# Moving the store of one row of flags ahead of a loop of copies on ScalarE's queue

## The chip, the cores and the metric

The kernel runs on one core of a Trainium2 chip. The metric is the device time in microseconds (us), from three timed runs; lower is better. One more execution was recorded by the hardware profiler, and all rows below are from it.

## What is computed

Four graph layers on 100,000 nodes of 128 features and 25,000 edges `src -> dst`, with `dst` sorted. Each layer normalises the rows, applies ReLU, gathers the rows of the edges, transforms them, sums them by segment and adds the sums to `x`:

```python
edge_index = jnp.stack([src, dst])
h = jnp.maximum(_layernorm(x, axis=-1), 0.0)
x = x + _L0_gnn_ref(h, src, dst, edge_weight, ...)   # weighted messages, summed by src
h = jnp.maximum(_layernorm(x, axis=-1), 0.0)
x = x + _L1_gnn_ref(h, edge_index, edge_type_8, ...) # attention with 4 heads, summed by dst
h = jnp.maximum(_layernorm(x, axis=-1), 0.0)
x = x + _L2_gnn_ref(h, edge_index, ...)              # hypergraph: by dst, then by src
h = jnp.maximum(_layernorm(x, axis=-1), 0.0)
x = x + _L3_gnn_ref(h, node_vec1, node_vec1_n2, src, dst, ...)  # tensor product, summed by dst
```

## The kernel before

**Stages.** Each of five engines has an instruction stream of its own, written by hand and synchronised by semaphores: SyncE (SP), GpSimd (POOL), TensorE (PE), ScalarE (ACT) and VectorE (DVE). The program has eight stages. `stage_end(eng, n)` is a barrier: an engine raises the semaphore `stage` by one and waits for `5 * n` (L279 to L282), so no engine enters stage 2 before all five have ended stage 1.

**Groups.** The edges are padded to 196 tiles of 128, and `GROUP = 4` tiles make a group, so that there are `NG = 49` groups. Buffers of a group lie in a ring of `UNROLL = 4`.

**Stage 1** prepares the edges and copies the node table. Two strands matter here.

The first strand is the **dense copy** of `x` into the working table: 71 chunks of 704 KB are loaded by SP into five buffers (L457), biases and three columns are added (`dense_chunk`, L391 to L398), and the chunks are stored by SP (L462). POOL does the additions for the first 25 chunks, VectorE those for the last 46 (`dense_rest`, L1429), the last of them followed by the 32 rows that are left over (L1437 to L1440).

The second strand is **the order by `src`**. VectorE sorts the keys with TensorE's help (`sort`, L1529). `unpack` (L1350) then gives the edges' indices `idx["e_s"]` and raises `e_ready`. With these, POOL gathers the 64-byte records of the edges in the new order, four indirect DMAs to a group, 196 in all (`gathers("BY_SRC", ...)`, L606, issued at L567). ScalarE copies each group out of the ring into `rec_s` and raises `R["taken"]` (`keep_records`, L992 to L998, whose copies the profile puts at L995). After the sort VectorE does `dense_rest`, and only then works out, with the neighbours' keys in `prevl` and `nextl`, the row of flags that says where `src` repeats; its program is:

```python
sort(key_f, meanwhile)
dve.wait_ge(keys_stored, 48)
unpack(idx["e_s"], 3)

dense_rest()
dve.wait_ge(keys_in, 64)
run_flags(keyl, prevl, nextl, "src")
targets(idx["add_s"])
dve.wait_ge(R["taken"], 2 * NG)
```

`run_flags` raises `flags_ready` at L1374: to 1 for the `dst` flags, to 2 for the clipped ones and to 3 for the `src` flags. ScalarE's `store_flags(which, n)` (L1024) waits for `flags_ready` to be `n` and issues the store of 98 KB (L1027). The stored flags are read by SP in stage 2 (L493).

POOL's gathers run ahead of ScalarE's copies by the ring's four groups and no further. For group `g` of 4 and up POOL waits at L561, with `free = R["taken"]` and `done_before = NG`:

```python
pool.wait_ge(free, G.g + (done_before - UNROLL + 1))
```

Since `dst` is sorted, the gather by `dst` is left out and `R["taken"]` stands at `NG` before the gather by `src` begins (L1007).

**Stages 2 to 8** are the four layers. In each, POOL issues indirect gathers of rows (L567) or indirect adds into the table (L581), and the other engines work on the rows: stage 2 (`GCN`) from 572.5 us, stage 3 (`GAT`) from 1190 us, stage 4 (softmax over the segments, no work of POOL's) from 1690 us, stage 5 (`GATSUM`) from 1773 us, stage 6 (`HYP`) from 2143 us, stage 7 (`HYPSUM`) from 2402 us and stage 8 (`TP`) from 3032 us.

Of the kernel before, what the change touches and what calls it, by code (L numbers as in the profile page):

```python
# [136 lines left out]
def for_groups(eng, body, order=None):  # L137


    for g in range(UNROLL):  # L140
        start = order.off if order else 0
        body(group(g))
        steady = order.off - start if order else 0
    first = order.off if order else 0
    with eng.Fori(1, NG // UNROLL) as i:
        if order:
            order.base = i * (UNROLL * steady) - UNROLL * steady
            order.off = first
        for place in range(UNROLL):
            body(Group(i, place))  # L150
        if order:
            assert order.off == first + UNROLL * steady, (order.off, first, steady)
    if order:
        order.base, order.off = 0, first + (NG // UNROLL - 1) * UNROLL * steady
    assert NG % UNROLL == 1
    body(group(NG - 1))


def build_gnn(nc, x, src, dst, edge_attr_4, edge_attr_8, edge_weight, node_vec1, node_vec1_n2,
# [15 lines left out]
    with ctx:  # L175
# [108 lines left out]
        def of_rows(name):  # L284
            return recs_in if name == "BY_DST" else rows_in
# [82 lines left out]
        def cols4(tile, G, width=4):  # L368
            return tile[:, bass.ds(G.g * width, width)] if not isinstance(G.g, int) else tile[:, G.g * width:(G.g + 1) * width]
# [596 lines left out]
        def _(act):  # L966
# [25 lines left out]
            def keep_records(name, to, n):  # L992
                def body(G):
                    of_rows(name).wait(act, name, G)
                    S_.copy(cols4(to, G, 4 * n).rearrange("p (t c) -> p t c", c=n),  # L995
                           rows_r[G.place][:, 0:4 * REC].rearrange("p (t c) -> p t c", c=REC)[:, :, 0:n]
                           ).then_inc(R["taken"], 1)
                for_groups(act, body)  # L998
# [10 lines left out]
            def exchange_keys(which, n_keys, n_done):  # L1009

                act.wait_ge(keys_ready, n_keys)
                k = keys_dram[which]
                act.dma_start(k[1:EP + 1].rearrange("(q f) -> q f", f=F), keyl).then_inc(keys_stored, 16)
                act.dma_start(k[0:1].unsqueeze(0), edge_mark[0:1, 0:1]).then_inc(keys_stored, 16)
                act.dma_start(k[EP + 1:EP + 2].unsqueeze(0), edge_mark[0:1, 1:2]).then_inc(keys_stored, 16)
                act.wait_ge(keys_stored, 48 * n_done)

            def neighbours(which, n):
                k = keys_dram[which]
                act.dma_start(prevl, k[0:EP].rearrange("(q f) -> q f", f=F)).then_inc(keys_in, 16)  # L1020
                act.dma_start(nextl, k[2:EP + 2].rearrange("(q f) -> q f", f=F)).then_inc(keys_in, 16)
                act.wait_ge(keys_in, 32 * n)

            def store_flags(which, n):  # L1024

                act.wait_ge(flags_ready, n)
                act.dma_start(flags_dram[which].rearrange("(q f) -> q f", f=F), same[which]).then_inc(flags_stored, 16)  # L1027
# [8 lines left out]
            act.wait_ge(recs_stored, 16)  # L1036
            exchange_keys("src", 3, 2)
            neighbours("src", 2)
            keep_records("BY_SRC", rec_s, 4)
            act.wait_ge(R["taken"], 2 * NG)  # L1040
            store_flags("src", 3)
            act.wait_ge(flags_stored, 48)
            stage_end(act, 1)

# [809 lines left out]
```

## Time and profile before

| | us |
|---|---|
| median of 3 runs | 3658.36 |
| lowest and highest | 3658.29 and 3664.91 |
| time of the profiled execution | 3658.36 |
| its span, first to last instruction | 3656.2 |
| busy in the span: POOL | 2667.2 |
| PE | 1827.7 |
| DVE | 1501.0 |
| ACT | 968.7 |
| mean granted TensorE clock | 0.644 of full |

The profiled execution's time is the median. Its span lies 2.16 us under it. Busy time is that of instructions; waits, and DMA issues of SP and ACT, are not in it.

### The profile page before, as it was taken

To read this page: it belongs to the slowest core of one execution; us is meant where nothing else is said; L and a number is where in the kernel's file an instruction comes from. 1 tells how busy PE (TensorE), PEld (TensorE's weight loads), DVE (VectorE), ACT (ScalarE), POOL (GpSimd) and SP (SyncE) were. 2 spreads that over 40 slices of the span, in tenths; PEclk is the share of its full clock that TensorE was granted. 3 is DMA by queue.
4 is the path that set the end of the run, shared out by engine and by line. 5 is a ranking of instruction groups with operands and counts; after the bars stand their busy time and mean duration, and the time that the engine had idled before them with its cause. 6 is when DMAs were issued, how large, how long until landed. Compare 5 with 4: busy or idle time off the path is not lost.

```text
span 3656.2 us, 33805 instructions
## 1 busy us (share of the span) xinstructions
PE 1827.7 (50%) x7735; PEld 1369.5 (37%) x7735; DVE 1501.0 (41%) x4382; ACT 968.7 (26%) x2608; POOL 2667.2 (73%) x2277
## 2 busy tenths in 40 slices
PE   0010004777600699996799813466666664776000
PEld 0000003555400477775576613343343334665000
DVE  1985423555400344444533337732222225997000
ACT  0000003444300354543111125532222223554000
POOL 0726777778888777772588877768888887778887
PEclk9999998777655555555555555555555557999555
DMA  2977942335444222221355546655555555667443
GB/s 84 271 169 247 332 159 70 85 85 67 54 36 36 52 55 54 54 54 26 64 76 71 59 84 158 157 127 104 106 102 102 102 95 145 175 172 128 36 36 34
DMA packets 380200, 377.03 MB, mean 103 GB/s; under 512 B 76369, under 2 KB 307635, under 8 KB 379823
## 3 DMA queue, kind: packets, MB, share of 16 engines
q0 software_dynamic: 156800, 133.81, 27.4%
q1 hardware_dynamic: 182834, 209.37, 18.1%
q10 hardware_dynamic: 40512, 33.32, 4.0%
q14 instruction: 42, 0.34, 0.0%
q8 instruction: 12, 0.20, 0.0%
HBM read 227.20 MB, written 149.12 MB: 103 GB/s over the span
## 4 chain that ended last, share of the span: by engine, by line
POOL 35%; issue 10%; PE 3%; DMA 3%; DVE 1%; ACT 0%; POOLq 0%; ACTq 0%; DVEq 0%; SPq 0%
POOL out_dram L581 20%; POOL work L567 10%; POOL big L567 5%; DMA out_dram<-work,idx_add_d 2%; PE bank L836 1%; PE bank L835 1%; DMA out_dram<-big,idx_add_d 1%; PE bank L732 0%; DVE work L1679 0%; DVE work L1414 0%; DMA work<-out_dram,idx_src_d 0%; PE bank L891 0%; DVE work L1571 0%; DVE work L1419 0%; DMA work<-he,idx_last_s 0%
## 5 line engine op out<-in xcount | busy, mean ns | idle before, releaser
L1571 DVE TENSOR_TENSOR_SCAN work<-work,bank 128x512 f32<-128x512 f32 (+1 forms) x343 | 426.4, 1265 | 397.2 <-PE bank L732 228.6
L567 POOL DMA_INDIRECT work<-out_dram,idx_src_d x392 | 373.9, 954 | 124.2 <-issue 118.9
L581 POOL DMA_INDIRECT out_dram<-work,idx_add_d x196 | 308.4, 1574 | 152.0 <-ACT work L1134 93.2
L1056 ACT ACTIVATE work<-work 128x128 f32<-128x128 f32 x784 | 317.3, 481 | 323.3 <-DVE work L1566 229.5
L581 POOL DMA_INDIRECT out_dram<-work,idx_add_s x196 | 312.7, 1595 | 60.6 <-issue 58.8
L732 PE MATMUL bank<-ident,work 128*128 128x128 f32 x588 | 160.9, 430 | 383.5 <-ACT work L1056 200.0
L581 POOL DMA_INDIRECT out_dram<-big,idx_add_s x196 | 305.3, 1558 | 62.0 <-issue 54.0
L581 POOL DMA_INDIRECT out_dram<-big,idx_add_d x196 | 304.6, 1554 | 62.0 <-issue 54.6
L567 POOL DMA_INDIRECT work<-rec_d,idx_e_s x196 | 214.7, 1095 | 141.5 <-DVE idx_e_s L1354 82.1
L732 PEld LDWEIGHTS bank<-ident,work 128*128 128x128 f32 x588 | 113.1, 221 | 426.2 <-issue 155.4
L567 POOL DMA_INDIRECT work<-he,idx_last_s x196 | 193.9, 990 | 75.5 <-issue 59.4
L567 POOL DMA_INDIRECT big<-out_dram,idx_dst_s x196 | 189.0, 964 | 63.2 <-issue 59.4
L567 POOL DMA_INDIRECT big<-out_dram,idx_src_d x196 | 185.1, 944 | 62.0 <-issue 59.4
L775 PE MATMUL bank<-ident,work 128*128 128x128 f32 x392 | 96.3, 427 | 267.8 <-ACT work L1056 267.7
L567 POOL DMA_INDIRECT work<-out_dram,idx_dst_d x196 | 185.0, 944 | 59.7 <-issue 59.7
L1637 DVE TENSOR_TENSOR work<-work,w_K 128x1024 f32<-128x1024 f32 x49 | 60.5, 1234 | 328.5 <-DMA work<-out_dram,idx_dst_d 328.5
L1049 ACT ACTIVATE work<-work,eps_col 128x4 f32<-128x4 f32 (+1 forms) x196 | 58.4, 298 | 496.8 <-DVE work L1547 488.1
L743 PE MATMUL bank<-work 128*128 128x128 f32 x392 | 91.0, 407 | 189.0 <-ACT work L1056 115.3
L775 PEld LDWEIGHTS bank<-ident,work 128*128 128x128 f32 x392 | 77.2, 224 | 272.1 <-issue 231.8
L1771 DVE TENSOR_TENSOR big<-work,rec 128x128 f32<-128x128 f32 x196 | 70.4, 420 | 261.6 <-ACT work L1205 261.6
L1557 DVE BATCH_NORM_STATS2 work<-work 128x6 f32<-128x128 f32 x784 | 165.7, 279 | 1.7
L835 PE MATMUL bank<-negc,one 1*128 1x128 f32 x392 | 155.2, 497 | 15.9 <-DVE work L1702 15.9
(284 smaller groups left out, 4396.9 us busy)
## 6 DMA issues: line engine op xcount, KB each, us to landing
out_dram<-big SPq DMA_DIRECT2D x71, 726.0 KB, 7.9
big<-in_x_dram SPq DMA_DIRECT2D x71, 704.0 KB, 6.8
work<-flags_src SPq DMA_DIRECT2D x98, 256.0 KB, 4.0
work<-flags_dst SPq DMA_DIRECT2D x98, 256.0 KB, 3.6
edge_w<-big SPq DMA_DIRECT2D x49, 512.0 KB, 3.1
work<-edge_w ACTq DMA_DIRECT2D x49, 512.0 KB
work<-flags_clip SPq DMA_DIRECT2D x49, 256.0 KB, 4.4
he<-work SPq DMA_DIRECT2D x49, 256.0 KB, 2.6
```

The costliest lines, as they stand in the source:

```text
L567: g_.indirect_dma_start(to, None, table_ap, bass.IndirectOffsetOnAxis(ap=f[:, at_:at_ + 1], axis=0)).then_inc(of_rows(name).of(G), 16)
L581: g_.indirect_dma_start(table[:, :], bass.IndirectOffsetOnAxis(ap=of[:, at_:at_ + 1], axis=0), row, None, compute_op=ALU.add).then_inc(add ...
L732: last = T.transpose(out[:, t * P:(t + 1) * P], of[:, t * P:(t + 1) * P], ident[:, :])
L743: T.matmul(bank[G.slot][:, c], h_r[G.slot][:, c], diag_r[G.slot][:, c], start=True, stop=True)
L775: last = T.transpose(bank[2 * G.slot + t // 4][:, t % 4 * P:(t % 4 + 1) * P], h8[G.slot][:, t * P:(t + 1) * P], ident[:, :])
L835: T.matmul(o, one[0:1, :], negc1[0:1, :], start=True, stop=False)
L1049: S_.activation(s[:, 104:104 + tiles], s[:, 81:81 + 2 * tiles:2], ACT.Sqrt, bias=eps_col[:, :]).then_inc(S["dev"], 1)
L1056: last = S_.activation(h[:, t * P:(t + 1) * P], v(t), ACT.Relu, bias=stat[:, 8 + t:9 + t], scale=stat[:, t:t + 1])
L1557: done(V.bn_stats(s[:, 16 + 6 * t:22 + 6 * t], v(t)))
L1571: return V.tensor_tensor_scan(to, flag_r[G.place][rows, :], of, before if G.from_(1) else 0.0, ALU.mult, ALU.add)
L1637: done(V.tensor_tensor(t4(v8[G.slot]), r[:, :, 0:D], over(wts["K1"][:, :], W8), ALU.subtract))
L1771: return V.tensor_tensor(to[:, :, k_to:k_to + n, :], w_.broadcast_to([P, GROUP, n, MUL]), y[:, :, R_A4 + y_:R_A4 + y_ + n].unsqueeze(3).br ...
```

## The change

One call moves up by two lines in ScalarE's program: `store_flags("src", 3)`, that is its wait for `flags_ready` and its DMA issue, now stands ahead of the 49 groups' copies and not behind them. The last wait, for the three stores of flags to have landed, stays where it is.

```diff
             act.wait_ge(recs_stored, 16)
             exchange_keys("src", 3, 2)
             neighbours("src", 2)
+            store_flags("src", 3)
             keep_records("BY_SRC", rec_s, 4)
             act.wait_ge(R["taken"], 2 * NG)
-            store_flags("src", 3)
             act.wait_ge(flags_stored, 48)
             stage_end(act, 1)
```

The functions that it calls:

```python
def store_flags(which, n):
    act.wait_ge(flags_ready, n)
    act.dma_start(flags_dram[which].rearrange("(q f) -> q f", f=F), same[which]).then_inc(flags_stored, 16)
```

## Rows read from the trace of the kernel before

**Rows 1.** busy us (instructions) of PE, PEld, DVE, ACT, POOL; granted clock; DMA

```profile
319.40:497.40 178.00, 0.00 (x0) 0.00 (x0) 77.42 (x162) 6.32 (x31) 140.59 (x123) 1.00 1.01 332
515.40:569.00 53.60, 0.00 (x0) 0.00 (x0) 0.00 (x0) 2.24 (x11) 40.56 (x43) 1.00 0.08 7
...
572.50:1190.00 617.50, 300.42 (x1568) 234.68 (x1568) 236.57 (x737) 180.25 (x541) 494.28 (x392) 0.66 0.42 64
1190.00:1690.00 500.00, 433.02 (x1606) 342.62 (x1606) 213.67 (x1121) 242.88 (x580) 371.15 (x392) 0.50 0.23 53
1690.00:1773.00 83.00, 32.26 (x121) 23.67 (x120) 47.90 (x95) 8.54 (x16) 0.00 (x0) 0.50 0.08 26
...
3032.00:3656.20 624.20, 236.14 (x1764) 215.70 (x1764) 290.20 (x784) 176.50 (x491) 491.71 (x394) 0.73 0.55 105
```

**Rows 2.** whom POOL waited for, whole span: us, times, longest

```profile
POOL out_dram L581 <- ACT work L1134: 93.2, 3, 92.6
...
POOL work L567 <- SPq L281: 18.8, 2, 16.1
```

**Rows 3.** POOL in order of time: start, us, what [idle before <-releaser]

```profile
294.77 1.17 POOL L567 DMA_INDIRECT work<-rec_d,idx_e_s  x1 [82.10 <-DVE idx_e_s L1354]
...
319.47 0.94 POOL L567 DMA_INDIRECT work<-rec_d,idx_e_s  x1 [0.30 <-issue]
...
515.49 0.94 POOL L567 DMA_INDIRECT work<-rec_d,idx_e_s  x1 [0.30 <-issue]
...
567.91 0.94 POOL L567 DMA_INDIRECT work<-rec_d,idx_e_s  x1 [0.30 <-issue]
572.59 0.94 POOL L567 DMA_INDIRECT big<-out_dram,idx_dst_s  x1 [3.74 <-ACTq L281]
```

**Rows 4.** ScalarE in order of time (ACTq: a DMA issue)

```profile
306.15 1.28 ACT L995 ACT_TABLE_LOAD   x1 [216.95 <-DMA work<-rec_d,idx_e_s]
307.45 0.20 ACT L995 COPY rec_s<-work 128x16 f32<-128x16 f32 x1
...
570.32 0.20 ACT L995 COPY rec_s<-work 128x16 f32<-128x16 f32 x1 [4.68 <-DMA work<-rec_d,idx_e_s]
570.56 0.35 ACTq L1027 DMA_DIRECT2D flags_src<-work  x1
```

**Rows 5.** VectorE in order of time: end of the copy, flags

```profile
488.56 1.61 DVE L398 TENSOR_TENSOR big<-big,w_C 128x1408 f32<-128x1408 f32 x1
496.64 0.14 DVE L1437 COPY big<-wv_st 32x1 f32<-32x1 f32 x1 [6.47 <-DMA big<-in_node_vec_n_dram]
...
497.32 0.41 DVE L1374 TENSOR_TENSOR work<-work 98x256 f32<-98x256 f32 x1
```

**Rows 6.** the barrier's events on VectorE's and ScalarE's queues

```profile
L281 DVEq EVENT_SEMAPHORE  x1: 21/21/21, 571.4 to 571.4; - x1
L281 ACTq EVENT_SEMAPHORE  x1: 17/17/17, 572.3 to 572.3; - x1
```

**Rows 7.** SyncE's load issues: first and last of 22, of 41

```profile
123.36 0.39 SPq L457 DMA_DIRECT2D big<-in_x_dram  x1
...
215.60 0.39 SPq L457 DMA_DIRECT2D big<-in_x_dram  x1
...
303.27 0.39 SPq L457 DMA_DIRECT2D big<-in_x_dram  x1
...
481.86 0.38 SPq L457 DMA_DIRECT2D big<-in_x_dram  x1
```

**Rows 8.** a DMA queue from 303.2 to 481.9 us: packets, MB, share

```profile
q0 software_dynamic: 3919, 1.01, 2.8%
```

**Rows 9.** an earlier flags store: VectorE, then ScalarE's issue

```profile
240.96 0.42 DVE L1374 TENSOR_TENSOR work<-work 98x256 f32<-98x256 f32 x1
...
241.47 0.34 ACTq L1027 DMA_DIRECT2D flags_dst<-work  x1
```

**Rows 10.** the VectorE instruction that released POOL at 294.77

```profile
293.60 0.26 DVE L1354 TENSOR_SCALAR idx_e_s<-big 128x196 int32<-128x196 int32 x1
```

## The prediction, made before the changed kernel ran

> **What bounds the kernel now.** I read first the busy time by stretch, to see which engine sets the pace of each stage; then the waits of POOL, to see whether it ever waits for another; then POOL, ScalarE and VectorE in order of time through the second half of stage 1, where the change lies; last the events of the barrier.
>
> In every stage but stage 4 POOL's issue of indirect DMAs sets the pace. In stage 3 TensorE is busy for 433 of 500 us, yet POOL issues 392 gathers in it, each of 0.94 us with 0.3 us to the next, 1.248 us from one to the other (worked out below), and 392 x 1.248 = 489 us. Stage 2's 392 instructions are 196 gathers and 196 adds in 617.5 us, so that an add costs some 1.9 us, (617.5 - 196 x 1.248) / 196 [rows 1]. From the barrier of stage 1 to the end POOL has two long waits: 92.6 us through stage 4 and 16.1 us ahead of stage 7 [rows 2]. So what stage 1 gains or loses is passed on whole: all five engines leave it together, and POOL's work is then the same number of instructions.
>
> Within stage 1, POOL begins the gathers of records at 294.77 us and issues the last at 567.91 us [rows 3]. ScalarE copies that group at 570.32 us, issues the store of the flags at 570.56 us [rows 4], and POOL's first gather of stage 2 follows at 572.59 us [rows 3]. The chain that ends the stage is thus POOL's 196 gathers, then a landing, then the flags' store. VectorE is far from it: its dense copy ends at 490.17 us (488.56 + 1.61), the left-over rows land at 496.64 us, and the `src` flags are complete at 497.32 + 0.41 = 497.73 us [rows 5]. That is 190 us after ScalarE's first copy at 307.45 us [rows 4].
>
> **The change part by part.**
>
> *The wait, moved up.* ScalarE now waits for `flags_ready` to be 3 before its first copy of a group. VectorE raises it at about 497.7 us, so ScalarE stands from the moment the neighbours' keys are loaded, some 190 us. Behind it on its queue are the 49 copies, and for them waits POOL: with `R["taken"]` at 49 it may issue groups 0 to 3, sixteen gathers, and stops ahead of the seventeenth, which before was issued at 319.47 us [rows 3]. VectorE does not wait for POOL or ScalarE here (its next wait for `taken` comes after the flags), and SP does not either, so there is no circle.
>
> *When the flags come.* While POOL stands, its gathers no longer share the DMA engines with the dense copy. SP's load issues give the pace of that copy: with gathers beside it 41 issues from 303.27 to 481.86 us, 4.465 us a chunk; without, 22 issues from 123.36 to 215.60 us, 4.392 us a chunk [rows 7]. Over the stretch from 319.5 to 490 us, some 38 chunks, the difference of 0.073 us gives back 2.8 us. From below it could be nothing, if the two stretches differ by chance; from above, the gathers' queue held 2.8% of the DMA engines' time [rows 8], which is 4.8 us of 171. I take 2.8, the like-for-like pace. The flags then come at 494.9 us. In sentences of their own: the Trainium skill, in "DMA: Bandwidth & Descriptors", section "Issuing engines are not separate DMA queues", says that transfers started from any engine run on the same 16 DMA engines and interleave. By that rule the whole share of the gathers' queue comes back, and the sum would be 2 us lower; by the pace of the rows it is the sum here.
>
> *From the flags to POOL.* An earlier store of flags was issued 0.09 us after VectorE had them (241.47 against 240.96 + 0.42) [rows 9]. The issue takes 0.35 us, the table load ahead of the first copy 1.28 us and the copy 0.20 us [rows 4]; these 1.9 us now lie on the path. POOL's wake from another engine's semaphore was 0.91 us (294.77 against 293.60 + 0.26) [rows 3, 10]; the bound below is 0.3 us, its plain gap between two gathers. The seventeenth gather is at 494.9 + 0.1 + 1.8 + 0.9 = 497.8 us (rounded parts: 494.93, 0.09, 0.35, 0.02, 1.28, 0.20, 0.91).
>
> *The remaining gathers.* 180 are left (123 in the stretch to 497.4 us, 14 to 515.4 and 43 to the end; the first and third counts stand in [rows 1], and 196 - 16 = 180). Before, they took from 319.47 to 567.91 us, 248.4 us for 179 steps, 1.388 us each, because many were stretched beside the dense copy. Now none runs beside it. From 515.49 to 567.91 us, with VectorE and the DMA queues quiet, 42 steps took 52.42 us, 1.248 us each [rows 3]. So 179 x 1.248 = 223.4 us, and the last is issued at 721.2 us. The four records' buffers keep it so: a group's copy comes 2.4 us after its last issue [rows 3, 4] and POOL needs it three groups, 15 us, later. The bound above is the old 1.388 us, 25 us more.
>
> *The store itself, moved.* It was on the path at the end: VectorE reached the barrier at 571.4 us and ScalarE, once the store had landed, at 572.3 us [rows 6]. With the store landed long ago, VectorE's two casts end the stage and 0.9 us is saved. Bounds: 0 and the 1.7 us from the store's issue to ScalarE's event.
>
> *The sum.* The last gather moves by 721.2 - 567.9 = 153.3 us; less 0.9 us, stage 2 begins 152.4 us later. After it nothing changes but the time. The profiled execution took 3658.36 us, which is also the median, so **3658.4 + 152.4 = 3810.8 us**, 4.2% more.
>
> *TensorE's clock* is the one thing that could alter later stages, since TensorE now idles for 235 us ahead of stage 2 and not for 85. The granted clock stood at 1.00 through the idle stretches before 569 us, at 0.66 in stage 2 and at 0.50, its lower level of 1.2 GHz, in stages 3 and 4 [rows 1]. If stage 2 ran wholly at 0.50, its 300.4 us of matmuls would take 397 us of 617; the last stage's 236.1 us at 0.73 would take 345 of 624. POOL's issue covers both. Only stage 4, 83 us with POOL idle and 32.3 us of TensorE in it, is uncovered, and it is at the lower level already, so the price is between a gain of 16 us and nothing. I take nothing.
>
> **The rivals.**
>
> *A, the store is hidden and nothing waits.* If ScalarE's wait were met before POOL needs its ring, only the 0.9 us would be left: 3657.5 us. It decides if the flags come by about 342 us: a seventeenth gather 2.9 us after them and 179 steps of 1.248 us end at 568 us, as late as before. Against it speaks 497.7 us, and the order of VectorE's program, where nothing but the dense copy stands ahead of the flags. The Trainium skill, in "DMA: Bandwidth & Descriptors", section "Rules for kernel authors", advises to issue a DMA early, compute, and wait on its semaphore late, so that the fixed cost overlaps. By that rule the change is a gain of the store's 0.9 us, to 3657.5 us; the trace agrees that the store's cost is exposed, but the data are not there early.
>
> *B, the gathers were holding the dense copy back.* To repay the pause the copy would have to save 152 us over 38 chunks, 4.0 of 4.465 us. The stretch without gathers excludes it [rows 7]. A larger repayment of 5 to 12 us is conceivable: 3799 to 3806 us.
>
> *C, the gathers stay at the old pace.* If the stretched ones are not due to the dense copy, 179 x 0.140 = 25 us more: 3836 us. For it speaks nothing but the mean; against it the even steps after 515 us.
>
> *D, the ring works one group at a time* after the pause, POOL waiting for each copy: 3 x 1.248 + 2.4 + 0.2 + 0.9 = 7.2 us a group, 45 groups, 326 us for 225: 3912 us. The ring's four buffers speak against it.
>
> *E, the clock differs in stage 4*: up to 16 us less, 3795 us.
>
> **How the numbers follow.** Forecast 0.86, with a range of its own from 3804 to 3818 (repayment 0 to 4.8 us, wake 0.3 to 1.5 us, barrier 0 to 1.7 us, a few stretched gathers); A 0.03, B 0.05, C 0.03, D 0.01, E 0.02. The range reaches a little into B and E, and so runs from 3800 to 3820. A change of 0.2%, 7.3 us, is what a measurement of this kernel can tell from none. Slower by more: 0.97; within: A's 0.03, less a hundredth for a gain that no row shows.
>
> **What would show it.** ScalarE's first copy near 496.7 us and not 307.45; in the waits of POOL a new one of some 178 us (from 319.47, where the next gather would have been, to 497.8) ahead of a gather of records, released by ScalarE's copy; the gathers after it in steps of 1.25 us to about 721 us; ScalarE's flags store issued near 495 us; the first gather of stage 2 near 725 us, released by VectorE's event; and every later stage as long as before. The prediction is wrong if POOL passes its seventeenth gather before the flags, if the flags come before 485 us, or if a stage after the first differs by over 3 us.

## The result and the profile after

| | before | after |
|---|---|---|
| median, us | 3658.32 | 3812.64 |
| lowest and highest, us | 3657.01 and 3664.91 | 3812.34 and 3817.58 |
| profiled execution, us | 3658.36 | 3815.57 |
| its span, us | 3656.2 | 3813.2 |
| POOL's first gather of stage 2, us | 572.59 | 728.12 |

The ratio is 1.0421, 95% interval 1.0404 to 1.0440: slower by 4.2%, 154.3 us between the medians. The forecast was 3811 us, the range 3800 to 3820 us.

ScalarE in order of time in the changed kernel, its first copies and its last, answers to [rows 4]:

```profile
498.74 0.34 ACTq L1027 DMA_DIRECT2D flags_src<-work  x1
499.11 1.28 ACT L995 ACT_TABLE_LOAD   x1 [409.61 <-DVE work L1374]
500.41 0.52 ACT L995 COPY rec_s<-work 128x16 f32<-128x16 f32 x4
...
726.79 0.20 ACT L995 COPY rec_s<-work 128x16 f32<-128x16 f32 x1 [4.70 <-DMA work<-rec_d,idx_e_s]
```

ScalarE stands for 409.61 us until VectorE's line 1374, the flags, and then copies four groups at once. Before, its first copy was at 307.45 us. POOL in order of time answers to [rows 3]:

```profile
293.42 1.17 POOL L567 DMA_INDIRECT work<-rec_d,idx_e_s  x1 [80.30 <-DVE idx_e_s L1354]
...
315.62 0.94 POOL L567 DMA_INDIRECT work<-rec_d,idx_e_s  x1 [0.30 <-issue]
500.88 1.16 POOL L567 DMA_INDIRECT work<-rec_d,idx_e_s  x1 [184.31 <-ACT rec_s L995]
...
724.51 0.94 POOL L567 DMA_INDIRECT work<-rec_d,idx_e_s  x1 [0.30 <-issue]
728.12 0.94 POOL L567 DMA_INDIRECT big<-out_dram,idx_dst_s  x1 [2.67 <-DVEq L281]
```

The gather at 315.62 us is the sixteenth and that at 500.88 us the seventeenth. POOL is idle for 184.31 us between them, until ScalarE's copy. The prediction had some 178 us, counted from 319.47 us: the sixteenth gather now comes 2.6 us sooner than before (318.22 us there), and the seventeenth 3.1 us later than forecast. The remaining 179 steps take 724.51 - 500.88 = 223.63 us, 1.249 us each. The stage ends sooner behind the last gather, by 728.12 - 724.51 = 3.61 us for 4.68, and what releases POOL is now VectorE's event, no longer ScalarE's. The barrier's events, as in [rows 6]:

```profile
L281 ACTq EVENT_SEMAPHORE  x1: 38/38/38, 727.0 to 727.0; - x1
L281 DVEq EVENT_SEMAPHORE  x1: 21/21/21, 727.8 to 727.8; - x1
```

VectorE's flags and what they waited for, as in [rows 5], and SyncE's load issues, as in [rows 7] (the last 37 of them begin at 321.81 us):

```profile
497.57 0.14 DVE L1437 COPY big<-wv_st 32x1 f32<-32x1 f32 x1 [5.88 <-DMA big<-in_node_vec_n_dram]
...
498.25 0.41 DVE L1374 TENSOR_TENSOR work<-work 98x256 f32<-98x256 f32 x1
```

```profile
321.81 0.39 SPq L457 DMA_DIRECT2D big<-in_x_dram  x1
...
483.83 0.38 SPq L457 DMA_DIRECT2D big<-in_x_dram  x1
```

The flags are complete at 498.66 us, as late as before (497.73), though nothing of POOL's ran beside the copy. The busy time by stretch, as in [rows 1], the later stages moved by some 155 us:

```profile
319.40:497.40 178.00, 0.00 (x0) 0.00 (x0) 76.02 (x156) 0.00 (x0) 0.00 (x0) 1.00 0.97 325
...
725.80:1343.30 617.50, 300.56 (x1568) 235.11 (x1568) 236.86 (x739) 180.44 (x542) 493.79 (x392) 0.66 0.42 64
1343.30:1843.30 500.00, 429.26 (x1588) 338.87 (x1589) 212.23 (x1108) 240.47 (x574) 373.44 (x393) 0.50 0.23 53
1843.30:1926.30 83.00, 31.68 (x126) 24.31 (x125) 47.37 (x108) 10.18 (x19) 0.00 (x0) 0.50 0.06 20
3185.30:3809.00 623.70, 235.99 (x1764) 215.84 (x1764) 290.31 (x784) 176.47 (x491) 494.76 (x396) 0.73 0.55 105
```

POOL is idle in the first stretch, where it had issued 123 gathers. In the others the busy times and granted clocks are those of before: 300.6 us of TensorE at 0.66, 429.3 us at 0.50. From stage 2's first gather to the end of the span it is 3085.1 us for 3083.6. So 155.5 us of the two spans' difference of 157.0 us come from stage 1, and 1.5 us from the seven stages behind it.

### The profile page after: what moved, and what is told of

It is laid out like the page before. It is cut to its first block, busy times and chain, and to the rows that moved or that the text cites. A ratio compares the mean times of both kernels' runs of the same rounds, so it can differ in the third digit from the quotient of the medians.

```text
span 3813.2 us, 33804 instructions
## 1 busy us (share of the span) xinstructions
PE 1827.8 (48%) x7735; PEld 1370.3 (36%) x7735; DVE 1499.0 (39%) x4382; ACT 967.9 (25%) x2608; POOL 2642.2 (69%) x2277
## 4 chain that ended last, share of the span: by engine, by line
POOL 34%; issue 9%; PE 4%; DMA 2%; DVE 1%; ACT 0%; POOLq 0%; ACTq 0%; DVEq 0%; SPq 0%
POOL out_dram L581 20%; POOL work L567 9%; POOL big L567 5%; DMA out_dram<-work,idx_add_d 1%; PE bank L836 1%; PE bank L835 1%; PE bank L732 1%; PE bank L891 0%; DMA out_dram<-big,idx_add_d 0%; PE bank L898 0%; PE bank L879 0%; DVE work L1679 0%; DVE work L1414 0%; PE bank L886 0%; DVE work L1571 0%
## 5 line engine op out<-in xcount | busy, mean ns | idle before, releaser
L567 POOL DMA_INDIRECT work<-rec_d,idx_e_s x196 | 188.6, 962 | 323.7 <-ACT rec_s L995 184.3
L581 POOL DMA_INDIRECT out_dram<-work,idx_add_s x196 | 312.9, 1596 | 60.6 <-issue 59.1
L567 POOL DMA_INDIRECT big<-out_dram,idx_src_d x196 | 185.0, 944 | 62.0 <-issue 59.1
L775 PE MATMUL bank<-ident,work 128*128 128x128 f32 x392 | 96.4, 428 | 271.1 <-ACT work L1056 271.1
L743 PEld LDWEIGHTS bank<-work 128*128 128x128 f32 x392 | 76.9, 292 | 345.3 <-issue 345.3
```

The costliest lines, as they stand in the source:

```text
L567: g_.indirect_dma_start(to, None, table_ap, bass.IndirectOffsetOnAxis(ap=f[:, at_:at_ + 1], axis=0)).then_inc(of_rows(name).of(G), 16)
L581: g_.indirect_dma_start(table[:, :], bass.IndirectOffsetOnAxis(ap=of[:, at_:at_ + 1], axis=0), row, None, compute_op=ALU.add).then_inc(add ...
L743: T.matmul(bank[G.slot][:, c], h_r[G.slot][:, c], diag_r[G.slot][:, c], start=True, stop=True)
L775: last = T.transpose(bank[2 * G.slot + t // 4][:, t % 4 * P:(t % 4 + 1) * P], h8[G.slot][:, t * P:(t + 1) * P], ident[:, :])
```

## The experiments

Each kernel was timed beside the kernel before, four times, `store_late` and `flags_early` ten times. The kernel before was measured anew each time: its median was 3658.32 us beside `after`, 3659.99 us beside the next four rows and 3659.87 us beside the last four. The ratio is to these, with its 95% interval. "Flags" is the end of VectorE's flags by `src`, the three next columns are POOL's seventeenth and last gather of records and its first of stage 2, all in us from the profiled execution.

| kernel | median, us | ratio | flags | 17th | last | stage 2 |
|---|---|---|---|---|---|---|
| before | 3658.32 | 1 | 497.73 | 319.47 | 567.91 | 572.59 |
| after | 3812.64 | 1.0421 (1.0404 to 1.0440) | 498.66 | 500.88 | 724.51 | 728.12 |
| `wait_only` | 3815.0 | 1.0422 (1.0404 to 1.0439) | 500.33 | 502.16 | 725.71 | 730.27 |
| `store_late` | 3659.31 | 0.9999 (0.9989 to 1.0009) | 496.62 | 316.75 | 566.80 | 570.37 |
| `store_mid` | 3694.74 | 1.0089 (1.0072 to 1.0106) | 500.96 | 321.24 | 605.96 | 609.53 |
| `flags_early` | 3657.46 | 0.9992 (0.9983 to 1.0002) | 307.56 | 318.61 | 565.30 | 568.85 |
| `ring16_after` | 3753.53 | 1.0252 (1.0235 to 1.0269) | 500.60 | 321.48 | 666.57 | 670.12 |
| `steps2_before` | 3629.45 | 0.9918 (0.9902 to 0.9935) | 523.36 | 276.78 | 537.37 | 541.85 |
| `steps2_after` | 3837.59 | 1.0487 (1.0469 to 1.0504) | 519.67 | 521.89 | 745.99 | 749.54 |
| `steps2_early` | 3624.54 | 0.9908 (0.9891 to 0.9924) | 266.74 | 276.81 | 533.26 | 536.75 |

**The wait without the store** (`wait_only`), against before:

```diff
             neighbours("src", 2)
+            act.wait_ge(flags_ready, 3)
             keep_records("BY_SRC", rec_s, 4)
             act.wait_ge(R["taken"], 2 * NG)
             store_flags("src", 3)
```

> ScalarE waits for flags_ready 3 ahead of the record copies, but issues the store of the flags where the kernel before has it, at the end. Theory (the wait stops the copies, and these stop POOL at its seventeenth gather): as slow as the changed kernel, plus the 1.1 us that its trace shows the store's place to save at the barrier (3.61 us from POOL's last gather to the next stage's first, against 4.68), some 3813.7 us, ratio 1.042. Rival (the early store itself disturbs the gathers or the dense copy): no early store, so no cost, 3658 us.

It took 3815.0 us. ScalarE, then POOL, in order of time:

```profile
500.39 1.28 ACT L995 ACT_TABLE_LOAD   x1 [410.79 <-DVE work L1375]
501.69 0.52 ACT L995 COPY rec_s<-work 128x16 f32<-128x16 f32 x4
...
728.24 0.35 ACTq L1027 DMA_DIRECT2D flags_src<-work  x1
```

```profile
502.16 1.09 POOL L567 DMA_INDIRECT work<-rec_d,idx_e_s  x1 [182.86 <-ACT rec_s L995]
...
730.27 0.94 POOL L567 DMA_INDIRECT big<-out_dram,idx_dst_s  x1 [3.62 <-ACTq L281]
```

The store is issued at the end, as before, and the pause is there all the same. So the wait makes the loss, and the DMA that moved with it none that can be seen. ScalarE's event again ends the stage, and POOL's next gather comes 4.56 us behind its last.

**The store ahead of the last group only** (`store_late`), and **behind the 24th** (`store_mid`), against before. `keep_records` calls `store_flags("src", 3)` ahead of a given round of its loop of four groups:

```diff
-            def keep_records(name, to, n):
+            def keep_records(name, to, n, split=None):
...
-                for_groups(act, body)
+                if split is None:
+                    return for_groups(act, body)
+                for g in range(UNROLL):
+                    body(group(g))
+                for first, last in ((1, split), (split, NG // UNROLL)):
+                    if first == split:
+                        store_flags("src", 3)
+                    if first < last:
+                        with act.Fori(first, last) as i:
+                            for place in range(UNROLL):
+                                body(Group(i, place))
+                body(group(NG - 1))
...
-            keep_records("BY_SRC", rec_s, 4)
+            keep_records("BY_SRC", rec_s, 4, 12)       # store_mid: 6
             act.wait_ge(R["taken"], 2 * NG)
-            store_flags("src", 3)
```

> The store of the flags, with its wait, stands ahead of the copies of the last group only (the 49th), near 566 us, when the flags have been ready for 68 us. Theory: no pause; only the exposed store of the barrier is hidden, 1.1 us less than before: 3657.2 us, the first gather of the next stage released by VectorE's event and 3.6 us behind the last gather of records. Rival (the store's place costs something wherever it stands ahead of a copy): over 3658 us.

> The store of the flags, with its wait, stands behind the copy of the 24th group, which comes at 440 us, so ScalarE stands from there to 498 us. Theory: POOL may issue 28 groups, 112 gathers, at 1.447 us each until 457 us, then pauses to 501 us; 83 steps of 1.249 us bring the last gather to 604.6 us for 567.9; less 1.1 us, 35.6 us more: 3694 us. Rival (the cost is all or nothing, by whether ScalarE waits at all): 3812 us. Rival (the pause is repaid by POOL): 3658 us.

`store_late` shows no difference that can be measured, 0.9999 (0.9989 to 1.0009), where 1.1 us less, 0.9997, was expected; its trace has the step behind the last gather at 3.57 us for 4.68, released by VectorE:

```profile
570.37 0.94 POOL L567 DMA_INDIRECT big<-out_dram,idx_dst_s  x1 [2.63 <-DVEq L281]
```

`store_mid` took 3694.74 us, where 3694 was expected. POOL's pause in it, in order of time:

```profile
502.12 0.94 POOL L567 DMA_INDIRECT work<-rec_d,idx_e_s  x1 [37.58 <-ACT rec_s L995]
```

37.58 us of pause where the changed kernel has 184.31, since POOL had only the groups up to the 28th to issue ahead. So the loss is neither all or nothing nor repaid: it grows with the gathers that POOL still has to issue once the flags are there, 84 here and 180 in the changed kernel.

**The flags early** (`flags_early`), against after:

```diff
                 dve.wait_ge(dvec_in, 80)
-                with dve.Fori(POOL_STEPS, STEPS) as i:
+                for q in range(DBUF):
+                    dense_chunk(V, dve, POOL_STEPS, q)
+                src_flags()
+                with dve.Fori(POOL_STEPS + 1, STEPS) as i:
...
+            def src_flags():
+                dve.wait_ge(keys_in, 64)
+                run_flags(keyl, prevl, nextl, "src")
+                targets(idx["add_s"])
+
             dense_rest()
-            dve.wait_ge(keys_in, 64)
-            run_flags(keyl, prevl, nextl, "src")
-            targets(idx["add_s"])
```

> The changed kernel, but VectorE works out the flags by src after its first five chunks of the dense copy and not after its last. Theory: the flags are ready near 312 us, ahead of POOL's seventeenth gather at 319 us, so nothing pauses and the store's exposed end is hidden: 3657.2 us. Rival (the place of the store on ScalarE's queue costs, whenever the flags come): 3812 us. If VectorE's extra 4 us near 308 us delay the copy of x, that is hidden, as POOL's gathers end 70 us after it.

It took 3657.46 us, 0.9992 (0.9983 to 1.0002). ScalarE's queue is in the order of the changed kernel, and nothing is lost:

```profile
307.15 0.41 DVE L1374 TENSOR_TENSOR work<-work 98x256 f32<-98x256 f32 x1
```

```profile
568.85 0.94 POOL L567 DMA_INDIRECT big<-out_dram,idx_dst_s  x1 [2.60 <-DVEq L281]
```

The place of the store is harmless once its data come ahead of POOL's seventeenth gather. Stage 2 begins 3.7 us sooner than before. 1.1 us of it is the barrier's step and 0.5 us an earlier first gather; the gathers took 271.1 us from the first to the last, for 273.1 in before and 273.8 in `store_late`. Whether the early flags bear on those 2 us is open.

**A deeper ring** (`ring16_after`), against after, with one semaphore for each of 16 groups of records:

```diff
-            every_group(gathers("BY_SRC", rec_d, [idx["e_s"]], R["taken"], REC, done_before=NG))
+            for g in range(NG):
+                if g >= DEPTH:
+                    pool.wait_ge(R["taken"], NG + g - DEPTH + 1)
...
-            keep_records("BY_SRC", rec_s, 4)
+            for g in range(NG):
+                c0 = (g % DEPTH) * 4 * REC
+                act.wait_ge(deep[g % DEPTH], 64 * (g // DEPTH + 1))
...
```

> The changed kernel with a ring of 16 groups for the gathered records instead of 4 (a semaphore for each, ScalarE's copies unrolled). Theory (the depth of the ring sets how much POOL does before it pauses): POOL issues 64 gathers and not 16 before the flags, so 48 fewer are left after 500.9 us, at 1.249 us each: 60 us less than the changed kernel, 3752.7 us. Rival (once ScalarE stands, the whole gather is late, whatever the ring holds): 3812.6 us.

It took 3753.53 us. ScalarE, then POOL, in order of time:

```profile
502.35 1.78 ACT L1053 COPY rec_s<-work 128x16 f32<-128x16 f32 x16
```

```profile
389.24 0.94 POOL L614 DMA_INDIRECT work<-rec_d,idx_e_s  x1 [0.30 <-issue]
502.82 1.17 POOL L614 DMA_INDIRECT work<-rec_d,idx_e_s  x1 [112.64 <-ACT rec_s L1053]
```

POOL issues 64 gathers before it stands at 390.2 us, ScalarE then copies 16 groups in a row, and 131 steps of 1.25 us are left. 48 gathers fewer are worth 59.1 us of the medians, 1.23 us each.

**Fewer chunks of the copy for POOL** (`steps2_before`, `steps2_after`, `steps2_early`), against before, after and `flags_early`:

```diff
-POOL_STEPS = 5
+POOL_STEPS = 2
```

> The kernel before with POOL adding the first 10 chunks of the dense copy and not 25, VectorE the other 61. In the trace of before VectorE's sort does 64 instructions in 53 us beside POOL's additions and 210 in 74 us without them, so the sort ends some 30 us sooner, POOL's gathers of records begin near 264 us and the dense copy ends near 527 us, 36 us later. Theory (POOL's 196 gathers end the stage): the last gather near 546 us, the next stage 22 us sooner, 3638 us. Rival (the dense copy, later now, sets the end): 3658 us or more.

> The changed kernel with the same shift of chunks. Theory (the flags' time, which is that of the end of the dense copy, plus 2.2 us and 179 gathers of 1.249 us sets the end): the flags near 534 us, the seventeenth gather near 536 us, the last near 760 us, the next stage near 763.7 us for 728.1: 35.6 us slower than the changed kernel, 3848 us. So what speeds up the kernel before by 22 us slows this one by 36 us. Rival (the change adds a fixed cost of 154 us to whatever stage 1 takes): 3638 + 154 = 3792 us.

> The store early, as in the changed kernel, the flags worked out after five chunks of VectorE's, and POOL with 10 chunks. Theory: no pause, so it follows the kernel before with 10 chunks, less the 1.1 us of the store's exposed end: 3637 us. Rival (VectorE's extra 4 us now delay the dense copy, which has only some 15 us to spare): up to 4 us more, 3641 us.

They took 3629.45, 3837.59 and 3624.54 us. The signs are those of the theory and not those of a fixed cost: one edit makes the kernel before 28.9 us faster than 3658.32 us and the changed kernel 25.0 us slower than 3812.64, and the distance between the two grows from 154 to 208 us. The sizes missed by 8.6, 10.4 and 12.5 us. The sort gained more than was worked out, so that the gathers began at 252.7 us and not at 264, and the dense copy's end with it: flags at 523.4 and 519.7 us for the 534 expected. POOL's first and seventeenth gathers in `steps2_after`:

```profile
252.80 1.17 POOL L567 DMA_INDIRECT work<-rec_d,idx_e_s  x1 [105.05 <-DVE idx_e_s L1354]
...
521.89 1.16 POOL L567 DMA_INDIRECT work<-rec_d,idx_e_s  x1 [244.11 <-ACT rec_s L995]
```

What holds in the three kernels where the flags come last and the ring has four groups, so that 180 gathers are left, is the step from the flags to the last gather: 225.9 us (after), 225.4 (`wait_only`), 226.3 (`steps2_after`). `steps2_early` is faster than both kernels of the study, 0.9908 (0.9891 to 0.9924) of before. Its gain over `steps2_before` lies within the two intervals.

## Why the prediction held, and which step missed

- *The wait, moved up, stands POOL at its seventeenth gather.* Shown: the trace's 184.31 us, and `wait_only`. The pause's length depends on the flags' time (`flags_early`, `steps2_after`) and on the ring (`ring16_after`).
- *When the flags come: this step missed.* The pause was to give 2.8 us back to the dense copy, with 4.8 us as the upper bound. The flags came at 498.66 us, 3.7 us behind the forecast of 494.9. Over SyncE's last 37 load issues a chunk took 4.46 us in before and in `store_late`, 4.36 in `flags_early`, 4.43 in `steps2_before` and 4.42 in `steps2_early`, all with gathers beside them; without, it took 4.50 us in after, 4.53 in `wait_only` and 4.39 in `steps2_after`. The means are 4.43 with and 4.48 without, and each group spreads over more than that difference. So nothing measurable is given back. The forecast had compared two stretches of one trace, which differ in more than the gathers, and took 0.07 us a chunk from a pace that varies by 0.18 from one profile to another: here are the first and last of the 37 issues in `flags_early` and in `wait_only`, the two ends of that spread.

```profile
320.35 0.39 SPq L457 DMA_DIRECT2D big<-in_x_dram  x1
...
477.14 0.38 SPq L457 DMA_DIRECT2D big<-in_x_dram  x1
```

```profile
321.38 0.39 SPq L457 DMA_DIRECT2D big<-in_x_dram  x1
...
484.64 0.38 SPq L457 DMA_DIRECT2D big<-in_x_dram  x1
```

The DMA queues tell the same. From 319.4 to 497.4 us they held (packets, MB, share of the 16 engines), first in the kernel before, then in the changed one:

```profile
q1 hardware_dynamic: 60188, 57.98, 97.5%
q0 software_dynamic: 4028, 1.04, 3.0%
```

```profile
q1 hardware_dynamic: 60030, 57.87, 97.0%
```

The queue of the copy (q1) moved as much beside the gathers' queue (q0) as without it. The share of q0 lay on top and was not taken over. In the Trainium skill, "DMA: Bandwidth & Descriptors", section "Issuing engines are not separate DMA queues" has all transfers run on the same 16 DMA engines and interleave. The prediction worked out from this that the whole share would come back, its 4.8 us, and took 2.8 us from the rows; neither came in these runs. Why not, no run tells.
- *From the flags to POOL.* 0.08 us to the issue, 0.34 us for it, 1.28 us for the table load: as forecast. POOL's wake was overstated: its gather began at 500.88 us, 0.27 us behind the first copy's end (500.41 + 0.20), and not 0.91. In `wait_only` it is 0.27 us too. From the flags to the seventeenth gather it took 2.2 us for 2.9, which by luck took back 0.6 us of the flags' 3.7.
- *The remaining gathers.* 223.63 us for 223.4. The old, stretched pace (rival C) did not come, nor a group at a time (rival D).
- *The store, moved.* 1.07 us saved behind the last gather, for 0.9. By itself too small to be seen in the times.
- *The later stages.* 1.5 us more for 0: 2.2 us more between the first gather of stage 3 and the first add of stage 5 (585.1 us for 582.9), and 0.7 us less in the others together; the granted clocks are the same. Rival E did not come.
- *Rival A* is what `flags_early` does, 3657.46 us for 3657.5. The advice of the Trainium skill, "DMA: Bandwidth & Descriptors", section "Rules for kernel authors", to issue a DMA early and wait for it late, holds in that kernel, whose trace hides the store (3.55 us behind the last gather for 4.68); in the changed one it holds for the DMA alone, and the wait ahead of the issue costs 154 us.

The sum came to 3810.8 us and the median is 3812.64 us. In the trace, the seventeenth gather is 3.1 us late against the forecast, the rest of stage 1 within 0.1 us of it and the later stages 1.5 us longer. That makes up nearly all of the 4.8 us between the sum and the profiled execution, 3815.57 us. That the median lies only 1.8 us from the sum owes something to luck: the executions of this one kernel spread over 5 us.

## What to carry to other kernels

A wait that moves up an engine's queue holds everything behind it, and through ring buffers the engines that feed it: find the time at which the awaited thing is ready, and the last buffer that the feeder may fill without an answer. If the feeder sets the stage's end, its new end is that time plus the work it then has left (here 498.7 + 2.2 + 223.6 = 724.5 us), and the loss is by how much this passes its old end (567.9 us), whatever the moved DMA costs. To hide a small store, move it only to where its data are already there, or bring the data forward first.

## What had not been expected of the hardware

VectorE is slowed more beside POOL's additions than the totals behind the expectation of `steps2_before` had suggested: 15 chunks fewer for POOL were to end the sort some 30 us sooner, and it was 42. Three instructions of one form and size in VectorE's sort in the kernel before, in order of time, and then the addition of POOL's beside which the third ran:

```profile
204.94 0.29 DVE L1301 TENSOR_TENSOR big<-big 128x128 f32<-128x128 f32 x1
205.16 0.28 DVE L1302 TENSOR_TENSOR big<-big 128x128 f32<-128x128 f32 x1
205.47 3.12 DVE L1301 TENSOR_TENSOR big<-big 128x128 f32<-128x128 f32 x1
```

```profile
205.25 3.20 POOL L398 TENSOR_TENSOR big<-big,w_C 128x1408 f32<-128x1408 f32 x1
```

Line 1301 takes 0.29 us and then 3.12 us. The long one begins 0.22 us after POOL's addition and ends 0.14 us after it. The Trainium skill, in "GPSIMD Engine Reference", section "Specifications", has GpSimd share its ways into SBUF with VectorE and contend with VectorE's instructions of two SBUF inputs; these rows agree, with 2.8 us more for VectorE's instruction beside POOL's addition of 3.20 us. With 10 chunks added by POOL and not 25, `unpack` releases POOL's gathers at 252.7 us for 294.8: 42 us for 15 additions fewer, 2.8 us each.
